# Attention scores computed a second time with keys on partitions, the minus maximum as contraction rows

## The chip, the cores and the metric

One core of one Trainium2 chip. The metric is the device time of one execution of the whole program, in microseconds (us), as the median of several runs. TensorE (PE) multiplies and transposes into PSUM, VectorE (DVE), ScalarE (ACT) and GpSimd (POOL) work on tiles, SyncE (SP) issues the DMAs. Each engine executes its own instructions in order and waits on semaphores.

## What is computed

```python
x = x + 0.5 * ffn(layernorm(x))      # 16 experts, gate, shared expert
x = x + attention(layernorm(x))
x = x + 0.5 * ffn(layernorm(x))
# attention: 4096 tokens, 256 features, H = 16 heads of D = 16, chunks of T = 128 tokens (C = 32)
s_intra = einsum('bhctd,bhcsd->bhcts', q, k) * scale
intra = einsum('bhcts,bhcsd->bhctd', softmax(s_intra), v)
k_means, v_means = k.mean(axis=3), v.mean(axis=3)          # one mean per chunk
s_inter = where(causal, einsum('bhctd,bhjd->bhctj', q, k_means) * scale, -inf)
inter = einsum('bhctj,bhjd->bhctd', softmax(s_inter), v_means)
out = (intra + inter) @ wo.T + bo
```

## The kernel before

Three stages run one after the other: `ffn`, `attention`, `ffn`. Only attention is changed. It works through 8 blocks of 512 tokens, each of four chunks of 128 tokens (n is the number of a chunk, j its place in the block b, s = b % 2 the buffer). For each engine a function `chunk` writes out by hand the order of its instructions; `loop_last` runs `body`, two blocks, with the first and the last one unrolled.

A block is prepared in pieces, woven into the four chunks of the block before: `piece(k)` of TensorE projects queries and keys (j = 0, `project`, L1646 on), makes the means' keys and values and the values (j = 1) and transposes x of the block after next (j = 3). Projections are made with operands split in two fp32r parts, three products each (`split3`, L115). ScalarE copies the high part of each result (L1329, L1332, L1338), VectorE forms the low part (L1449, L1454). SP stores queries and keys to HBM (L1214, L1220) and loads them back stacked: 96 rows, of three terms by two heads by 16 features (L1226, L1236), so that one matmul gives the split product for two heads. `QE` is the query stack of a block, `KB` the key stack, [rows, chunk, pair of heads, head in the pair, key].

A chunk has four groups i of four heads. `scores` (L1679): two matmuls into one of two banks `S`, queries on partitions, 2 x 128 keys and heads along the row. VectorE takes the maximum over keys (L1484) and subtracts it (L1488), ScalarE exponentiates (L1343), TensorE transposes the four 128 x 128 matrices into a turn bank (`turn`, L1703), ScalarE copies them to SBUF (`evacuate`, L1320), and `products` (L1727) multiplies them with the values; a column of ones in the values gives the sum for the division. The scores against means (`inter_scores` L1695, mask and maximum L1495 and L1499, GpSimd's subtraction L1290, exponential L1349, `inter_turn` L1710, `inter_products` L1719) run for all heads at once, once a chunk. `heads` (L1511) divides and adds both; `heads_turn` (L1735) and `output` (by L115) project the result, and VectorE adds the residual (L1532).

PSUM has eight banks: two of scores, four turn banks, one for the means (`IB`) and one for the products (`OB`). `take` (L1631) makes TensorE wait until the last user of a turn bank has been read; `turn_bank` gives banks by a use's number modulo four. In chunk n TensorE turns group 0, turns the means' probabilities, turns the heads of chunk n-1, and then alternates products of n with scores of n+1.

The SP queue is one order too (L1240 on): per block the store of y, the load of x two blocks ahead, `store(b + 1)` and `load(b + 1)`.

## Time and profile before

| | us |
|---|---|
| median of 3 runs | 2246.43 |
| runs | 2239.82 to 2257.17 |
| profiled execution, its time | 2249.48 |
| its span, first to last instruction | 2247.7 |
| mean granted TensorE clock | 0.926 |

The profiled execution is one run; all rows below are from it, with times in us from the start of its span. Attention occupies about 835 to 1420 us of it. A group of instructions shows its busy time and the mean duration in ns; matmuls are pipelined, so groups overlap by their run-out, and the time that a group costs is the distance from its start to the next one's. Idle time before an instruction is put down to the instruction that released it.

### The profile page before, as it was taken

The page shows a single profiled execution, that of the slowest core. Times are in us where ns is not written, and L with a number is a line of the kernel's source. Part 1 is how long each engine was busy: PE and PEld are TensorE (multiplying, and loading weights), DVE is VectorE, ACT ScalarE, POOL GpSimd, SP SyncE. Part 2 cuts the span into 40 slices and gives each one's busy share as a digit, 9 for nine tenths or more (in the row PEclk, how much of TensorE's full clock was granted, in tenths as well). Part 3 has the DMA queues.
Part 4 walks back from the last instruction along what each step waited for, and adds up shares of the span by engine and source line. Part 5 has one row for each costly group of instructions (what it writes and reads, how often), then busy time and mean ns, then how long its engine had stood idle before and what let it go on. Part 6 is the DMA issues. An engine that isn't in the chain of part 4 may idle for free. (4 is left out here: it accounts for less than half of the span.)

```text
span 2247.7 us, 36936 instructions
## 1 busy us (share of the span) xinstructions
PE 2028.8 (90%) x12628; PEld 1794.1 (80%) x12628; DVE 1508.8 (67%) x3068; ACT 846.2 (38%) x1450; POOL 454.4 (20%) x346
## 2 busy tenths in 40 slices
PE   5997999999999946898898989499979999999997
PEld 4886888888888845888788888478868888888886
DVE  6773767777777636766777768577557777776763
ACT  6332333333333313443544445443323333333332
POOL 0001123232323241011010110000103232323232
PEclk9999999999999977777888889599989999999998
DMA  7322444444545324344234430552234443545441
GB/s 251 71 28 39 127 120 115 118 113 113 119 114 118 95 61 104 94 113 99 71 65 106 113 97 17 169 136 29 38 112 120 114 118 108 127 106 123 107 125 19
DMA packets 150600, 226.53 MB, mean 101 GB/s; under 512 B 23456, under 2 KB 97760, under 8 KB 150240
## 3 DMA queue, kind: packets, MB, share of 16 engines
q1 hardware_dynamic: 117472, 182.16, 29.3%
q0 software_dynamic: 33024, 43.01, 11.4%
q8 instruction: 63, 1.03, 0.2%
q14 instruction: 41, 0.34, 0.1%
HBM read 170.06 MB, written 63.44 MB: 104 GB/s over the span
## 5 line engine op out<-in xcount | busy, mean ns | idle before, releaser
L115 PEld LDWEIGHTS f_e_o<-f_w_part,f_e_h_part 128*128 128x128 f32 x3072 | 406.6, 190 | 29.8 <-DVE f_e_h_part L384 8.9
L115 PE MATMUL f_e_o<-f_w_part,f_e_h_part 128*128 128x256 f32 x3072 | 415.1, 285 | 7.6 <-DVE f_e_h_part L384 7.6
L115 PE MATMUL f_e_g<-f_xth,f_w_part 128*128 128x512 f32 x1024 | 371.9, 404 | 20.9 <-PEq L141 20.9
L361 ACT ACTIVATE f_e_gelu<-f_e_g 128x512 f32<-128x512 f32 x256 | 153.9, 601 | 613.4 <-PE f_e_g L115 613.4
L115 PE MATMUL f_e_u<-f_xth,f_w_part 128*128 128x512 f32 x1024 | 360.6, 393 | 0.0
L368 DVE TENSOR_TENSOR f_e_h<-f_e_gelu,f_e_u 128x512 f32<-128x512 f32 x256 | 175.4, 685 | 258.9 <-ACT f_e_gelu L361 169.4
L994 DVE TENSOR_TENSOR f_w_part<-f_w_raw,f_w_part 128x768 fp32r<-128x768 f32 x248 | 236.3, 953 | 70.1 <-ACT f_w_part L953 70.1
L115 PEld LDWEIGHTS f_e_g<-f_xth,f_w_part 128*128 128x128 f32 x1024 | 193.9, 189 | 57.9 <-issue 21.3
L115 PEld LDWEIGHTS f_e_u<-f_xth,f_w_part 128*128 128x128 f32 x1024 | 192.9, 188 | 43.9
L953 ACT ACTIVATE f_w_part<-f_w_raw 128x768 fp32r<-128x768 f32 x248 | 209.4, 844 | 27.4 <-DMA f_w_raw<-in_expert_w 27.3
L115 PE MATMUL f_e_g<-f_xtl,f_w_part 128*128 128x512 f32 x512 | 203.2, 397 | 0.0
L115 PE MATMUL f_e_u<-f_xtl,f_w_part 128*128 128x512 f32 x512 | 200.1, 391 | 0.0
L384 DVE TENSOR_TENSOR f_e_h_part<-f_e_h,f_e_h_part 128x512 fp32r<-128x512 f32 x256 | 177.3, 693 | 8.8
L914 POOL DMA_INDIRECT f_gathered<-table,f_index x120 | 123.6, 1030 | 264.2 <-DVE f_index L326 235.8
L924 POOL DMA_INDIRECT x_after_ffn<-f_e_out,f_index x60 | 105.7, 1761 | 279.5 <-ACT f_e_out L966 247.6
L924 POOL DMA_INDIRECT out<-f_e_out,f_index x60 | 106.0, 1767 | 274.7 <-ACT f_e_out L966 261.0
L1727 PEld LDWEIGHTS at_heads_ps<-at_v,at_probs_t 128*128 128x128 f32 x1024 | 149.3, 223 | 0.6
L1727 PE MATMUL at_heads_ps<-at_v,at_probs_t 128*128 128x17 f32 x1024 | 147.3, 279 | 0.0
L1320 ACT ACTIVATE at_probs_t<-at_turn 128x512 f32<-128x512 f32 x128 | 76.0, 593 | 156.3 <-PE at_turn L1703 155.3
L1290 POOL TENSOR_TENSOR at_inter<-at_inter,at_inter_max 128x512 f32<-128x512 f32 x32 | 33.6, 1049 | 460.5 <-DVE at_inter_max L1499 460.5
L375 DVE CAST f_e_h_part<-f_e_h 128x512 fp32r<-128x512 f32 x256 | 112.8, 440 | 8.8
L115 PEld LDWEIGHTS f_s_o<-f_w_part,f_s_h_part 128*128 128x128 f32 x768 | 99.7, 190 | 20.1 <-DVE f_s_h_part L384 9.1
(208 smaller groups left out, 3320.3 us busy)
## 6 DMA issues: line engine op xcount, KB each, us to landing
f_w_raw<-in_expert_w SPq DMA_DIRECT2D x248, 384.0 KB, 3.1
at_q_stack<-q_rows SPq DMA_DIRECT2D x24, 512.0 KB, 8.4
at_k_stack<-k_rows SPq DMA_DIRECT2D x192, 64.0 KB, 6.5
table<-f_p_xn SPq DMA_DIRECT2D x16, 512.0 KB, 4.5
q_rows<-at_q_part SPq DMA_DIRECT2D x32, 256.0 KB, 2.4
k_rows<-at_k_part SPq DMA_DIRECT2D x32, 256.0 KB, 2.6
f_p_x<-in_x SPq DMA_DIRECT2D x8, 512.0 KB, 5.5
x_after_ffn<-f_s_y POOLq DMA_DIRECT2D x8, 512.0 KB, 6.0
```

Of the source, the lines that this page charges most:

```text
L115: ins = pe.matmul(out, lhs[a], rhs[b], start=first and n == 0, stop=last and n == 2, skip_group_check=True)
L361: self.nc.scalar.activation(self.GEL[u % 2][:], self.GP[u % 2][:], ACT.Gelu).then_inc(self.gelu_done, 1)
L368: dve.tensor_tensor(self.HF[u % 2][:], self.GEL[u % 2][:], self.UP[u % 2][:], ALU.mult).then_inc(self.hf_ready, 1)
L375: ins = engine.tensor_copy(self.HP[u % 2][0][:], self.HF[u % 2][:])
L384: engine.tensor_tensor(self.HP[u % 2][1][:], self.HF[u % 2][:], self.HP[u % 2][0][:].bitcast(F32), ALU.subtract).then_inc(self.ready, 1)
L914: pool.indirect_dma_start(XG[q][:, t, :], None, table, bass.IndirectOffsetOnAxis(IDX[q][:, t:t + 1], 0)).then_inc(gathered[q], 16)
L924: pool.indirect_dma_start(acc, bass.IndirectOffsetOnAxis(IDX[q][:, t:t + 1], 0), EO[q][:, t, :], None, compute_op=ALU.add).then_inc(scatte ...
L953: nc.scalar.activation(W[0][:, place(u), :], WR[:, u % RAW, :], ACT.Copy).then_inc(w_hi, 1)
L994: dve.tensor_tensor(W[1][:, place(u), :], WR[:, u % RAW, :], W[0][:, place(u), :].bitcast(F32), ALU.subtract).then_inc(w_lo, 1)
L1290: pool.tensor_tensor(SI[:], SI[:], IM[:].unsqueeze(2).broadcast_to([P, H, NC]), ALU.subtract).then_inc(sem["isub_ready"], 1)
L1320: nc.scalar.activation(out, in_, ACT.Copy).then_inc(sem[done], 1)
L1727: ins = pe.matmul(OB[:, h * (HD + 1):(h + 1) * (HD + 1)], PT[i % 2][:, q * P:(q + 1) * P], V[s][:, j, h, :], start=True, stop=True)
```

## The change

The scores are computed twice. `scores` fills a single bank `S` two chunks ahead, and only its maximum is used: VectorE writes minus the maximum of every query and head (`maximum`), then splits it in a high and a low part (`maximum_parts`). TensorE transposes these 128 x 32 numbers (`shift_turn`), ScalarE copies them to SBUF (`shift`), and SP writes them with four DMAs into rows 96 to 99 of the query stack (`load_shift`). Rows 96 to 99 of the key stack hold, once and for all, a one for the head of the pair to which the row belongs (`own_pair`, `pairs_marked`). `scores_turned` then computes, for each head, keys on partitions and queries along the row, contraction 100: the score less its maximum, in one of two banks `ST`. ScalarE exponentiates from PSUM to SBUF (`probs`), and the products use this directly. The subtraction, the four turns and the four evacuations are gone. The turn banks are three; the block's pieces are moved: values and means at j = 0, x two blocks ahead at j = 1, queries at j = 2 and keys at j = 3, both two blocks ahead, and the stores and loads of SP with them.

In TensorE's functions and order (removed lines are left out in the three orders of `chunk`):

```diff
+            def shift_turn(n):
+                pe.wait_ge(sem["max_lo"], n + 1)
+                t_ = take(TURN_SHIFT, "mt_ready", n + 1)
+                pe.transpose(t_[0:4 * PAIRS, 0:P], MP[:].rearrange("q k a p -> q (k a p)").bitcast(F32),
+                             con["ident"]).then_inc(sem["mt_mm"], 1)
+
+            def scores_turned(n, j, s, i):
+
+                at_least(pe, sem["exp_ready"], 4 * n + i - 1)
+                if i == 0:
+                    pe.wait_ge(sem["shift_loaded"], 64 * (n + 1))
+                for q in range(4):
+                    h = 4 * i + q
+                    ins = pe.matmul(ST[i % 2][:, q * P:(q + 1) * P], KB[0:SHIFTED, j, h // 2, h % 2, :],
+                                    QE[s][0:SHIFTED, h // 2, j * P:(j + 1) * P], start=True, stop=True)
+                ins.then_inc(sem["st_mm"], 1)
...
+                if nxt:
+                    scores_turned(n + 1, j1, s1, 0)
+                products(n, b, j, s, 0)
+                if far:
+                    scores(n + 2, b2, j2, s2, 0)
+                if nxt:
+                    scores_turned(n + 1, j1, s1, 1)
+                if far:
+                    scores(n + 2, b2, j2, s2, 1)
                 if not start:
                     heads_turn(n - 1)
+                inter_turn(n)
+                products(n, b, j, s, 1)
                 piece(0)
+                if far:
+                    scores(n + 2, b2, j2, s2, 2)
+                if not start:
+                    output(n - 1)
                 if nxt:
+                    scores_turned(n + 1, j1, s1, 2)
+                inter_products(n, b, j, s)
+                products(n, b, j, s, 2)
+                if far:
+                    scores(n + 2, b2, j2, s2, 3)
+                piece(1)
                 if nxt:
                     if j == TPB - 1:
                         pe.wait_ge(sem["km_ready"], DC * (b + 2))
+                    inter_scores(n + 1, j1, s1)
+                    scores_turned(n + 1, j1, s1, 3)
+                products(n, b, j, s, 3)
                 piece(2)
+                if far:
+                    shift_turn(n + 2)
                 piece(3)
```

Of ScalarE's:

```diff
+            def probs(n, r, i):
+                act.wait_ge(sem["st_mm"], 4 * n + i + 1)
+
+                at_least(act, sem["pv_mm"], 4 * (n - 2) + i + 1)
+                nc.scalar.activation(PT[r][i][:], ST[i % 2][:], ACT.Exp, scale=SCALE).then_inc(sem["exp_ready"], 1)
+
+            def shift(n):
+                act.wait_ge(sem["mt_mm"], n + 1)
+                at_least(act, sem["shift_loaded"], 64 * n)
+                copy(MT[:], TB[TURN_SHIFT][0:4 * PAIRS, 0:P], "mt_ready")
...
+                if nxt:
+                    probs(n + 1, r, 0)
+                    probs(n + 1, r, 1)
                 if not start:
                     heads_high(n - 1)
+                inter_turned(n)
                 piece(0)
                 if nxt:
+                    probs(n + 1, r, 2)
                 piece(1)
                 if nxt:
+                    probs(n + 1, r, 3)
+                if nxt:
                     inter(n + 1)
                 piece(2)
+                if far:
+                    shift(n + 2)
                 piece(3)
+                if j == 0 and not last:
+                    nm.root(act, b + 2, s)
```

Of VectorE's:

```diff
+            def maximum(n, i):
                 dve.wait_ge(sem["s_mm"], 4 * n + i + 1)
-                dve.tensor_reduce(MX[:, i, :], s4, AX_X, ALU.max).then_inc(sem["max_ready"], 1)
-                dve.wait_ge(sem["max_ready"], 4 * n + i + 1)
-
-                at_least(dve, sem["pt_mm"], 4 * (n - 1) + i + 1)
-                dve.tensor_tensor(PB[:, i], s4, MX[:, i, :].unsqueeze(2).broadcast_to([P, 4, P]),
-                                  ALU.subtract).then_inc(sem["sub_ready"], 1)
+                if i == 0:
+                    at_least(dve, sem["max_lo"], n)
+                dve.tensor_reduce(NM[:, :, 2 * i:2 * i + 2].rearrange("q a p -> q p a"),
+                                  S[:].rearrange("q (p a k) -> q p a k", a=2, k=P), AX_X, ALU.max,
+                                  negate=True).then_inc(sem["max_ready"], 1)
+
+            def maximum_parts(n):
+
+                dve.wait_ge(sem["max_ready"], 4 * (n + 1))
+                at_least(dve, sem["mt_mm"], n)
+                dve.tensor_copy(MP[:, 0], NM[:]).then_inc(sem["max_hi"], 1)
+                dve.wait_ge(sem["max_hi"], n + 1)
+                dve.tensor_tensor(MP[:, 1], NM[:], MP[:, 0].bitcast(F32), ALU.subtract).then_inc(sem["max_lo"], 1)
...
+                if far:
+                    maximum(n + 2, 0)
+                    maximum(n + 2, 1)
                 if not start:
                     heads_low(n - 1)
+                if far:
+                    maximum(n + 2, 2)
                 piece(0)
                 if j:
                     output(n - 1, j - 1, s, i)
                 elif not start:
                     output(n - 1, TPB - 1, 1 - s, i)
+                inter_heads(n)
+                piece(1)
+                if far:
+                    maximum(n + 2, 3)
+                    maximum_parts(n + 2)
                 if nxt:
+                    inter(n + 1)
                 heads(n)
                 piece(2)
                 piece(3)
+                if not last:
+                    if j == 0:
+                        statistics(b + 2, s, i + 2)
+                        norm(b + 2, s)
+                    if j == 1:
+                        x_means(b + 2)
```

Of SP's:

```diff
+            def load_shift(n):
+                b, j = n // TPB, n % TPB
+                sp.wait_ge(sem["mt_ready"], n + 1)
+                at_least(sp, sem["st_mm"], 4 * (n - 2 * TPB + 1))
+                for r in range(4):
+                    sp.dma_start(QE[b % 2][STACK + r:STACK + r + 1, :, j * P:(j + 1) * P].bitcast(F32),
+                                 MT[r * PAIRS:(r + 1) * PAIRS, :].bitcast(F32)).then_inc(sem["shift_loaded"], 16)
+
+            store_q(0)
+            store_k(0)
+            load_q(0)
+            for j in range(TPB):
+                load_k(0, j)
+            load_x(2)
+            store_q(1)
+            for n in range(2):
+                load_shift(n)
+            for n in range(NC):
+                b, j = n // TPB, n % TPB
+                if n + 2 < NC:
+                    load_shift(n + 2)
+                if j == 0:
+                    if b:
+                        sp.wait_ge(sem["y_ready"], TPB * b)
+                        sp.dma_start(out_v[:, (b - 1) * TPB:b * TPB, :],
+                                     Y[(b - 1) % 2][:]).then_inc(stored[(b - 1) % 2], 16)
+                    if b + 1 < NB:
+                        store_k(b + 1)
+                        load_q(b + 1)
                 if b + 1 < NB:
-                    store(b + 1)
-                    load(b + 1)
+                    if j == 0:
+                        load_k(b + 1, 0)
+                    if j < TPB - 1:
+                        load_k(b + 1, j + 1)
+                if j == 2 and b + 3 < NB:
+                    load_x(b + 3)
+                if j == 3 and b + 2 < NB:
+                    store_q(b + 2)
```

## Rows read from the trace of the kernel before

**Rows 1.** Windows: stretch, us, busy us by engine, PEclk, DMA share, GB/s.
```profile
903.30:1326.00 422.70, 376.59 (x2329) 350.51 (x2329) 290.62 (x618) 192.38 (x330) 50.84 (x48) 0.80 0.36 89
1357.10:1399.80 42.70, 39.69 (x321) 37.22 (x321) 36.01 (x69) 24.25 (x46) 4.19 (x4) 0.99 0.06 20
```

**Rows 2.** TensorE's waits, 900 to 1420: total us, times, longest.
```profile
PE at_turn L1735 <- DVE at_k_part L1454: 21.4, 7, 3.4
PE at_turn L1735 <- DVE at_v L1462: 9.4, 7, 1.4
PE at_turn L1735 <- DVE at_xt_part L1435: 7.0, 5, 1.5
PE at_turn L1735 <- DVE at_heads L1519: 6.7, 11, 1.3
PE at_turn L115 <- DVE at_xt_part L1435: 4.0, 5, 0.8
...
PE at_inter_ps L1695 <- DVE at_inter_heads L1508: 2.7, 5, 0.5
```

**Rows 3.** Timeline of TensorE, after two of its gaps: start, us.
```profile
1187.19 0.64 PE L1735 MATMUL at_turn<-const_ident,at_heads 128*128 128x128 f32 x2 [3.05 <-DVE at_k_part L1454]
...
1193.35 0.77 PE L1688 MATMUL at_scores<-at_k_stack,at_q_stack 96*128 96x256 f32 x2
...
1201.05 0.40 PE L1688 MATMUL at_scores<-at_k_stack,at_q_stack 96*128 96x256 f32 x2
...
1209.17 0.44 PE L1735 MATMUL at_turn<-const_ident,at_heads 128*128 128x128 f32 x2 [1.30 <-DVE at_v L1462]
...
1218.06 0.40 PE L1688 MATMUL at_scores<-at_k_stack,at_q_stack 96*128 96x256 f32 x2
```

**Rows 4.** Timeline of TensorE, a chunk of the last block at full clock.
```profile
1367.78 0.44 PE L1735 MATMUL at_turn<-const_ident,at_heads 128*128 128x128 f32 x2 [0.57 <-DVE at_heads L1519]
...
1368.06 0.60 PE L1703 MATMUL at_turn<-const_ident,at_probs 128*128 128x128 f32 x4
...
1368.49 1.01 PE L1719 MATMUL at_inter_ps<-at_v_means_by_head,at_inter_t 128*128 128x68 f32 x8
...
1371.77 1.11 PE L1695 MATMUL at_inter_ps<-at_k_means_by_head,at_q 128*128 128x256 f32 x4
...
1372.53 1.05 PE L115 MATMUL at_turn<-at_w_part,at_heads_t 128*128 128x256 f32 x6
...
1378.45 0.44 PE L1735 MATMUL at_turn<-const_ident,at_heads 128*128 128x128 f32 x2 [0.56 <-DVE at_heads L1519]
```

**Rows 5.** Timeline of TensorE, one projection at full clock.
```profile
1181.38 1.65 PE L115 MATMUL at_turn<-at_xt_part,at_w_part 128*128 128x512 f32 x6
```

**Rows 6.** Timeline, the means' scores from TensorE to ScalarE.
```profile
890.78 1.11 PE L1695 MATMUL at_inter_ps<-at_k_means_by_head,at_q 128*128 128x256 f32 x4
...
891.92 0.69 DVE L1495 TENSOR_TENSOR at_inter<-at_inter_ps,const_causal 128x512 f32<-128x512 f32 x1 [0.78 <-PE at_inter_ps L1695]
...
893.41 1.05 POOL L1290 TENSOR_TENSOR at_inter<-at_inter,at_inter_max 128x512 f32<-128x512 f32 x1 [10.38 <-DVE at_inter_max L1499]
...
895.55 0.61 ACT L1349 ACTIVATE at_inter_probs<-at_inter 128x512 f32<-128x512 f32 x1
```

**Rows 7.** Groups by form, 903 to 1326, VectorE and ScalarE: busy us, mean ns.
```profile
L1484 DVE TENSOR_REDUCE at_max<-at_scores 128x4 f32<-128x512 f32 x96 | 65.8, 685 | 17.9 <-PE at_scores L1688 17.6
...
L1471 DVE TENSOR_SCALAR at_k_means<-at_turn,at_bias_col 128x32 f32<-128x32 f32 x12 | 2.4, 242 | 0.0
...
L1320 ACT ACTIVATE at_heads_t<-at_turn 128x256 fp32r<-128x256 f32 x24 | 9.2, 384 | 29.9 <-PE at_turn L1735 29.9
...
L1329 ACT ACTIVATE at_q<-at_turn,at_bias_col 128x512 f32<-128x512 f32 x12 | 8.2, 686 | 21.9 <-PE at_turn L115 21.9
```

**Rows 8.** SP's issues in its timeline, and the landing times of q_rows' DMAs.
```profile
1117.20 1.80 SPq L1214 DMA_DIRECT2D q_rows<-at_q_part  x4
...
DMA to landing us min/median/max: 2.0/2.7/11.7
```

More of the change, by code:

```diff
@@ L1359, in heads_high @@
                 at_least(act, sem["y_mm"], n)
[L1360 removed]
+                copy(OT[0][:].rearrange("p c t -> p (c t)"), TB[TURN_HEADS][:, 0:D], "ot_hi")
             def chunk(n, j, s, b, final, start, last):
                 nxt = not (final and j == TPB - 1)
+                far = not (final and j >= TPB - 2)
+                r = (j + 1) % 2
                 def piece(k):
[L1366 to L1374 removed]
@@ L1414, in _ @@
                 x_high(1, c)
-            for i in range(3):
-                probs(0, i)
+            for g in range(DC):
+                queries(1, 1, g)
+            for g in range(DC):
+                keys_high(1, g)
+            shift(0)
+            shift(1)
+            for i in range(4):
+                probs(0, 0, i)
             inter(0)
@@ L1576, in chunk @@
                 piece(3)
-                if nxt:
-                    scores(n + 1, 3)
-                piece(4)
-                if j == 1 and not last:
-                    statistics(i + 1, b + 2, s)
-                if j == 2 and not last:
-                    nm.scale(dve, b + 2, s)
-                if j == 2 and not last:
-                    for t in range(TPB):
-                        norm(b + 2, s, t)
+                if not last:
+                    if j == 0:
[3 more added lines that the diff above has]
+                        x_means(b + 2)
             def body(i, last):
@@ L1628, in _, with take @@
         def _(pe):
-            pending = [None] * 4
-            def take(use, freed, value):
-                bank = turn_bank(use)
+            pending = [None] * 3
+            def take(bank, freed, value):
                 if pending[bank]:
@@ L1765, in chunk @@
-                turn(n, 0)
-                inter_turn(n)
+                    if j == 0 and not final:
+                        if k in V_PIECE:
+                            values(b + 1, V_PIECE.index(k))
+                        else:
+                            (key_means, value_means)[MEANS_PIECE.index(k)](b + 1)
+                    if not last:
+                        if j == 1 and k in X_PIECES:
+                            x_turn(b + 2, X_PIECES.index(k))
+                        if j in (2, 3) and k in PART_PIECE:
+                            project(b + 2, j - 2, PART_PIECE.index(k))
@@ L1826, in _ @@
                 x_turn(1, c)
-            for i in range(4):
-                scores(0, 0, 0, 0, i)
+            for k in range(2):
+                for g in range(DC):
+                    project(1, k, g)
+            for n in range(2):
+                for i in range(4):
+                    scores(n, 0, n, 0, i)
+                shift_turn(n)
             pe.wait_ge(sem["km_ready"], DC)
             inter_scores(0, 0, 0)
+            pe.wait_ge(sem["pairs_marked"], 1)
+            for i in range(4):
+                scores_turned(0, 0, 0, i)
             loop_last(pe, half, body)
```

347 lines of the change are left out of this document (145 added, 202 removed).

## The prediction, made before the change was run

> **What bounds the kernel now.** The page's slices of the span, read first, show the granted clock full in both FFN stages and lower in the middle, in attention. The windows come next: over six blocks of attention (422.7 us, 24 chunks, 17.6 us a chunk) TensorE is busy 89% at a mean granted clock of 0.80, VectorE 69%, ScalarE 46%; over the last four chunks, which prepare no further block, the clock is 0.99 and a chunk takes 10.7 us [rows 1]. So TensorE bounds this stage, in two ways: its work, and its clock. The waits say where it idles, per block of four chunks: 21.4/7 = 3.06 us behind the keys' remainder, 9.4/7 = 1.34 behind the values, 7.0/5 = 1.40 and 4.0/5 = 0.80 behind the transposed x, one 6.7/11 = 0.6 for the heads, 2.7/5 = 0.54 for the bank of the means' scores: 7.7 us [rows 2]. Almost all of it comes at the start of a chunk, where heads_turn needs a bank or the heads of the chunk before. The stall has a second price. After the 3.05 us gap that ends at 1187.19 a pair of score matmuls takes 0.77 us, and only at 1201.05, 13.9 us after the resumption, 0.40 us again [rows 3]: TensorE runs at the lower of its two levels (1.2 against 2.4 GHz) for the first 13.9 us after the gap, which costs 13.9/2 = 6.9 us of work.
>
> Work of a block at full speed: 422.7 less 6 x 7.7 idle less 0.20 x 422.7 = 84.5 of lower clock leaves 292 us, 48.7 us a block. A plain chunk has 9.7 us of it: 1367.78 to 1378.45 is 10.67, less about 1.0 of idle and run-out [rows 4]. The pieces for later blocks are the other 10 us.
>
> **The change, part by part.**
>
> TensorE, the turned scores. Per chunk 16 transposes of probabilities go; start to start four of them take 1368.49 - 1368.06 = 0.43 us at full clock, 0.11 each [rows 4]. In come 16 fp32r matmuls, 100 rows by 128 stationary columns, 128 moving columns. No row of before has an fp32r matmul with so few moving columns. Below: 0.11 as the transposes, with the same two shapes, so nothing changes. The nearest row is the pair at 256 columns, 0.40 at full clock with its run-out [rows 3]; half the columns cannot be dearer if the rate stays. Above: the price of a plain f32 matmul, which is two instructions; at 256 columns one takes (1372.53 - 1371.77)/4 = 0.19, so about 0.14 at 128 by taking the mean with the transposes' 0.11, hence 0.28 for a matmul [rows 4]. That would be 16 x 0.17 = 2.7 us more a chunk. I take 0.11, and keep 0.28 for a rival. One more transpose a chunk (the maxima) is 0.15. The other matmuls are the same in number and are only moved.
>
> The Trainium skill, TensorE: Matmul & The Clock Gate, section "Back-to-back issue gap", gives about 81 ns for a sustained pair of weight load and 128-column matmul. By it, an estimate from that page, the turned scores would be 16 x 0.03 = 0.5 us a chunk cheaper than the transposes and the whole 15 us lower; the transposes here, of the same two shapes, run at 0.11, so the sum stays with the row.
>
> VectorE. Four subtractions a chunk go (128x512 from PSUM, as the reduction of 0.685 us [rows 7]): 2.8 us. In come two operations of 128x32, by the 242 ns row of that width [rows 7]. It is not the bound at 69% and loses work, so this counts 0. ScalarE. Four evacuations of 128x512 go, 2.4 us, one copy of 32x128 comes: below the 0.384 of 128x256 and over half of it [rows 7], say 0.27. At 46% busy this counts 0 too, except where it lies in a chain, below.
>
> The shared bank S. scores(n+2, 1) now waits for the maximum of part 0: 0.69 on VectorE against 0.4 of turned scores between. About 0.3 us a chunk, half of that hidden when the clock is low; parts 2 and 3 have more than 0.8 us between. I take 0.3.
>
> The order at the end of a chunk is what decides. shift_turn(n+2) is TensorE's last instruction of a chunk but for piece 3, and the next chunk's first instruction, scores_turned of the same n+2 (in the next chunk's own counting n+1), waits for shift_loaded, that is for the four DMAs that put these very maxima into rows 96 to 99 of the query stack. TensorE's queue is in order: behind this wait stand the products, the scores and all else. The chain from the end E of inter_scores in the same chunk: VectorE adds the mask and takes the maximum; GpSimd subtracts, done 894.46 - 891.89 = 2.6 us after E; ScalarE's exponential, 0.61, is queued before the shift's copy, so 3.2 [rows 6]; VectorE is 0.25 later than in those rows, since maximum 3 (0.69) and the two small operations now stand before the mask: 3.45; the copy 0.27: 3.7; SP issues four DMAs, 1.80 us for four, the last one starting at 1.35: 5.1; and a DMA lands no sooner than 2.0 us after issue, median 2.7 for large ones (the new ones are 4 KB each, I take 2.2) [rows 8]: 7.3 us after E. TensorE meanwhile, at full clock: next group starts 0.36 before E, turned scores 0.43, products 0.8, transpose 0.15, run-out 0.2: done at E + 1.2. So 6.1 us of idle in a chunk with no piece. Pieces: j = 0 has values (as many columns as a projection, 1.65 less 0.16 of run-out = 1.49 [rows 5]) and value means, about 0.75: 6.1 - 2.2 = 3.9. j = 1 has a transpose of x, 0.45, and its 0.59 copy in ScalarE's queue before the shift: 6.2. j = 2 a projection 1.49, but two ScalarE copies of 0.686 [rows 7] before the shift: 6.0. j = 3 the projection and one copy: 5.3. Sum 21.4 us a block, 5.4 a chunk. Least: without the detour over the exponential, 0.15 + 0.3 + 0.1 + 1.35 + 2.0 = 3.9. Most: with a landing behind key loads (4 us more).
>
> What goes: the six present gaps (7.7 a block). heads_turn now comes two groups later, projections wait for no x of the moment, values come in the j = 0 chunk. I count them all as gone.
>
> The clock: each of four gaps a block is longer than those that cost 13.9 us at the lower clock, so each costs 6.9; four a block, 27.6. Bounds: today's loss of 14 a block (B below) to never regaining the higher level (C).
>
> Steady block after: 48.7 + 4 x 0.15 + 21.4 + 4 x 0.3 + 27.6 = 99.5 us against 70.45. Six blocks: +174 us. The next six chunks (1326 to 1399.8, 73.8 us before) after: 9.7 + 0.15 + 5.9 + 0.3 + 6.9 = 23 each, 138: +64. Prologue: the second projection falls in the 10 us in which TensorE waits for keys, but two chunks' maxima over one bank and the first shifts come before the first turned scores; estimate +5. SP's new order (loads of keys split by chunk, x and the query store moved) makes no wait that PE sees: after the shift of j = 0 it issues one store, four key stores, three query and twelve key loads, which by 0.45 each (1.80/4 [rows 8]) with gaps is some 12 us, shorter than a chunk of 25. If a chunk were 11 us it would be late. Total +243: 2249.5 + 243 = 2492.5 on the profiled execution (span 2247.7), which stands 3 us over the median of 2246.4; so 2490.
>
> **Rivals.**
> A. Same stall, turned scores at the f32 price: 2.7 us more a chunk, falling in the part at full clock, 31 chunks: +84, 2574. For: no row shows fp32r below 256 moving columns. Against: at 256 and 512 it is one pass.
> B. The stall is there, but shorter or without the extra lower clock (the loss stays at today's 14 us a block): block 48.7 + 0.6 + 21.4 + 1.2 + 14 = 86, +93; the six chunks 9.9 + 5.9 + 0.3 + 3.5 = 19.6, +44; +5: +142, 2388. For: after the 1.30 us gap that ends at 1209.17 score matmuls take 0.40 again at 1218.06, 9 us later and not 14 [rows 3]. Against: the new gaps are longer than any in the stage.
> C. The full clock never comes back in the stage: a chunk is 2 x 12.3 + 4.6 = 29.2, about 4.3 over forecast: +134, 2624.
> D. The other side: the shift rows land before TensorE asks. Then block 48.7 + 0.6 + 1.2 = 50.5 at full clock, -120; six chunks of 10.2, -13; +5: -128, 2121. It decides where the copy, four issues and landing (3.7 us at least) fit between shift_turn and the next instruction; there at most 0.75 us (piece 3 of j = 0) stands. Were a piece of 4 us there, it would hold.
> E. The parts cancel, within 1%: only by a stall under 1 us a chunk.
>
> **How the numbers follow.** Forecast 0.53, A 0.25, B 0.10, C 0.06, D 0.04, E 0.02. Time 2490. Range 2385 to 2620: down to B, up past A; C and D are out. This kernel's measurement can tell about 1% from no change: faster 0.04, within 1% 0.02, slower 0.94.
>
> **What would show it.** Right: in the profile after, TensorE's longest wait is the turned scores' line on a DMA into the query stack, about 30 times 4 to 6.5 us; attention chunks near 25 us; VectorE and ScalarE less busy; granted clock below 0.8 in this stage; FFN stages as before. The turned scores' group of four start to start 0.45 at full clock (A: about 1.1). Wrong: no such wait, or chunks near 11 to 13 us; or gaps with a clock that stays up (B).

## Result, and the profile after

The kernel after takes 2519.39 us (median of 4 runs, 2502.86 to 2538.41) against 2243.97 (4 runs, 2239.82 to 2257.17) of the kernel before on the same chip: a ratio of 1.122, interval 1.112 to 1.131. It is slower by 275 us in the medians. The profiled execution is the fastest of the four: 2502.86 us, its span 253.4 us longer than before's, and the trace accounts for that.

The page of the kernel after: span, busy time by engine, and the slices of TensorE's busy share and granted clock.

```profile
span 2501.1 us, 36951 instructions
...
PE 2172.1 (87%) x12660; PEld 1929.2 (77%) x12660; DVE 1449.6 (58%) x3005; ACT 783.0 (31%) x1354; POOL 454.4 (18%) x346
...
PE   5997999999999367877877877858997999999997
...
PEclk9998999999999665666666666559998999999999
```

Attention (slices 14 to 27 now) is both idle and slow: TensorE's digits fall to 7 and 8, the clock's to 6 and 5. The FFN stages show the digits they had. VectorE and ScalarE do less than before, 1449.6 against 1508.8 us and 783.0 against 846.2, and this buys nothing, as neither bounds the stage.

TensorE's two largest waits in attention, 880 to 1700 us, of the kernel after: total, times, longest. They answer to [rows 2].

```profile
PE at_scores_t L1757 <- DMA at_q_stack<-at_minus_max_t: 150.4, 30, 6.2
PE at_scores L1740 <- DVE at_minus_max L1533: 10.4, 6, 6.5
```

In the steady chunks the six old kinds of gap are gone. One new one has taken their place, 30 times, 5.0 us each. The second line is the prologue's.

Windows of the kernel after, columns as in [rows 1]: chunks 1 to 24 (with pieces), then four of the last plain chunks.

```profile
940.30:1518.30 578.00, 454.00 (x2352) 425.06 (x2352) 241.40 (x558) 142.74 (x256) 52.18 (x48) 0.67 0.26 65
1540.60:1634.00 93.40, 74.15 (x324) 70.88 (x325) 28.56 (x60) 16.62 (x32) 4.19 (x4) 0.50 0.05 15
```

The first line is 578.0 us where [rows 1] had 422.7 for the same 24 chunks: +155. The clock is 0.67 instead of 0.80, and 124 us are idle instead of 46. The second stands against the plain chunks of [rows 1]: 23.35 us a chunk instead of 10.7, at a clock of 0.50, that is the lower level throughout, where before it was 0.99. For the six chunks this is 133 against 73.8 us: +59. The rest is ahead of chunk 1, which starts at 940.34 instead of 903.3: +37. After the last chunk nothing changed. 155 + 59 + 37 = 251 of the 253.4.

The end of a chunk j = 0 in the timeline of the kernel after: start, duration, engine, operation.

```profile
1222.74 1.11 PE L1764 MATMUL at_inter_ps<-at_k_means_by_head,at_q 128*128 128x256 f32 x4
...
1224.39 0.69 DVE L1549 TENSOR_TENSOR at_inter<-at_inter_ps,const_causal 128x512 f32<-128x512 f32 x1
...
1225.88 1.05 POOL L1327 TENSOR_TENSOR at_inter<-at_inter,at_inter_max 128x512 f32<-128x512 f32 x1 [23.56 <-DVE at_inter_max L1553]
...
1226.40 0.27 PE L1747 MATMUL at_turn<-const_ident,at_minus_max_part 128*32 128x128 f32 x1
...
1226.97 0.63 ACT L1395 ACTIVATE at_inter_probs<-at_inter 128x512 f32<-128x512 f32 x1 [2.01 <-POOL at_inter L1327]
...
1227.50 0.25 ACT L1361 ACTIVATE at_minus_max_t<-at_turn 32x128 fp32r<-32x128 f32 x1
...
1227.78 2.69 SPq L1257 DMA_DIRECT2D at_q_stack<-at_minus_max_t  x4
...
1231.64 0.66 PE L1757 MATMUL at_scores_t<-at_q_stack,at_k_stack 100*128 100x128 f32 x4 [4.10 <-DMA at_q_stack<-at_minus_max_t]
```

Read it as a chain. The transposed maxima are there at 1226.67, and ScalarE copies them at 1227.50 only, behind the exponential that waits for GpSimd. SP's four issues take 2.69 us (0.67 each), and the last DMA lands 1.2 us after they end; TensorE resumes at 1231.64, having run out of work at 1227.54. The other three starts of the same block:

```profile
1160.99 1.12 PE L1757 MATMUL at_scores_t<-at_q_stack,at_k_stack 100*128 100x128 f32 x4 [5.50 <-DMA at_q_stack<-at_minus_max_t]
1184.49 1.12 PE L1757 MATMUL at_scores_t<-at_q_stack,at_k_stack 100*128 100x128 f32 x4 [5.84 <-DMA at_q_stack<-at_minus_max_t]
1207.62 1.12 PE L1757 MATMUL at_scores_t<-at_q_stack,at_k_stack 100*128 100x128 f32 x4 [5.30 <-DMA at_q_stack<-at_minus_max_t]
```

4.10 + 5.50 + 5.84 + 5.30 = 20.7 us a block. From 1136.15, the start one block earlier, to 1231.64 are 95.5 us (the mean of the six blocks is 578.0/6 = 96.3).

What a turned matmul costs, from the timeline of the kernel after at full clock: a group of four, and what starts behind it.

```profile
1219.46 0.56 PE L1757 MATMUL at_scores_t<-at_q_stack,at_k_stack 100*128 100x128 f32 x4
...
1219.86 1.06 PE L1782 MATMUL at_inter_ps<-at_v_means_by_head,at_inter_t 128*128 128x68 f32 x8
```

0.40 us for four, 0.10 each: no dearer than the transposes of [rows 4].

The prologue of the kernel after, TensorE and one row of VectorE:

```profile
880.66 2.90 PE L115 MATMUL at_turn<-at_xt_part,at_w_part 128*128 128x512 f32 x6 [1.45 <-ACT at_q_part L1372]
885.01 2.90 PE L115 MATMUL at_turn<-at_xt_part,at_w_part 128*128 128x512 f32 x6 [1.45 <-ACT at_q_part L1372]
...
892.73 4.42 DVE L1668 CAST at_k_stack<-at_own_pair 4x8192 fp32r<-4x8192 f32 x1
897.19 0.69 DVE L1533 TENSOR_REDUCE at_minus_max<-at_scores 128x4 f32<-128x512 f32 x1
897.93 0.79 PE L1740 MATMUL at_scores<-at_k_stack,at_q_stack 96*128 96x256 f32 x2 [6.50 <-DVE at_minus_max L1533]
899.51 0.79 PE L1740 MATMUL at_scores<-at_k_stack,at_q_stack 96*128 96x256 f32 x2 [0.79 <-DVE at_minus_max L1533]
```

Both halves of a projection use one bank now (`PART_PIECE` (0, 2), and `TURN_PIECE` gives bank 2 for both), so each waits 1.45 for its evacuation. VectorE copies the pair marks into the key stack, 4.42 us for four partitions, ahead of the first maxima. Then eight groups of scores go through the one bank S, one each 1.58 us.

### The profile page after: what moved, and what is told of

It reads as the page before. It is cut to its first block and busy times, and to the rows that moved or that the text cites. A ratio compares the mean times of both kernels' runs of the same rounds, so it can differ in the third digit from the quotient of the medians.

```text
span 2501.1 us, 36951 instructions
## 1 busy us (share of the span) xinstructions
PE 2172.1 (87%) x12660; PEld 1929.2 (77%) x12660; DVE 1449.6 (58%) x3005; ACT 783.0 (31%) x1354; POOL 454.4 (18%) x346
## 5 line engine op out<-in xcount | busy, mean ns | idle before, releaser
L1533 DVE TENSOR_REDUCE at_minus_max<-at_scores 128x4 f32<-128x512 f32 x128 | 88.6, 692 | 319.6 <-PE at_scores L1740 319.6
L1757 PE MATMUL at_scores_t<-at_q_stack,at_k_stack 100*128 100x128 f32 x512 | 118.5, 375 | 150.4 <-DMA at_q_stack<-at_minus_max_t 150.4
L1757 PEld LDWEIGHTS at_scores_t<-at_q_stack,at_k_stack 100*128 100x128 f32 x512 | 108.3, 286 | 165.9 <-DMA at_q_stack<-at_minus_max_t 89.6
L1794 PEld LDWEIGHTS at_heads_ps<-at_v,at_probs_t 128*128 128x128 f32 x1024 | 199.3, 289 | 1.4 <-issue 1.4
L1794 PE MATMUL at_heads_ps<-at_v,at_probs_t 128*128 128x17 f32 x1024 | 197.9, 333 | 1.4 <-DVE at_heads L1573 1.4
L1384 ACT ACTIVATE at_probs_t<-at_scores_t 128x512 f32<-128x512 f32 x128 | 76.4, 597 | 383.2 <-PE at_scores_t L1757 382.9
```

The source lines that it names most:

```text
L1384: nc.scalar.activation(PT[r][i][:], ST[i % 2][:], ACT.Exp, scale=SCALE).then_inc(sem["exp_ready"], 1)
L1533: dve.tensor_reduce(NM[:, :, 2 * i:2 * i + 2].rearrange("q a p -> q p a"), S[:].rearrange("q (p a k) -> q p a k", a=2, k=P), AX_X, ALU.max ...
L1757: ins = pe.matmul(ST[i % 2][:, q * P:(q + 1) * P], KB[0:SHIFTED, j, h // 2, h % 2, :], QE[s][0:SHIFTED, h // 2, j * P:(j + 1) * P], start= ...
L1794: ins = pe.matmul(OB[:, h * (HD + 1):(h + 1) * (HD + 1)], PT[j % 2][i][:, q * P:(q + 1) * P], V[s][:, j, h, :], start=True, stop=True)
```

## The experiments

Each kernel ran on one chip beside the kernel before, whose medians in the four series are 2239.3 to 2250.2 us. Differences below are between medians; ratios are to the kernel before of the same series. The series ran on different chips, so where two kernels come from different series, the ratios are the safer comparison.

**No shift rows.** The wait and the four rows are taken out of the turned scores of the kernel after; minus the maximum is left out of the exponent.

```diff
-                if i == 0:
-                    pe.wait_ge(sem["shift_loaded"], 64 * (n + 1))
-                    ... KB[0:SHIFTED, ...], QE[s][0:SHIFTED, ...]
+                    ... KB[0:STACK, ...], QE[s][0:STACK, ...]
```

> The changed kernel, but the turned scores contract over 96 rows only and wait for no DMA; the shift rows are still made and written, and nothing reads them. So the minus maximum is left out of the softmax. Theory (the wait for the shift rows costs its idle and, by the lower clock after it, as much again): all 30 waits and the lower clock go; blocks of about 50 us against 95.5, in all about 2150 (2120 to 2200). Rival (the turned matmuls or the single bank of scores slow the stage by themselves): the waits go but chunks stay above 15 us, 2300 or more.

Measured: 2366.0 us, ratio 1.055 (1.051 to 1.059). The wait is gone and 153 us with it, where the expectation had about 2150 us; 122 remain over the kernel before that the prediction's rival D had no room for. TensorE's longest wait, 940 to 1500, in this kernel:

```profile
PE at_scores L1741 <- DVE at_minus_max L1534: 33.9, 18, 5.2
```

and its window of 300 us inside attention:

```profile
1050.00:1350.00 300.00, 268.66 (x1497) 254.31 (x1496) 153.89 (x365) 89.36 (x163) 33.91 (x31) 0.71 0.33 85
```

One part is a wait that the old stall covered: TensorE waits for the bank S while VectorE normalises x at the end of a chunk j = 0 (4.0 us) before it takes the maximum. But in the same 300 us the kernel before was busy 268.07 us at a clock of 0.82, and this one is busy as long, 268.66, at 0.71. Idle time does not tell the two apart.

**Filled.** The kernel after with 24 matmuls of 512 columns into S, results unused, behind the last piece of each chunk: work in place of idle time.

```diff
                 piece(3)
+                if far:
+                    for _ in range(24):
+                        pe.matmul(S[:], W[0][:, 0, 0, 0:P], W[0][:, 0]..., start=True, stop=True)
```

> The changed kernel with 24 fp32r matmuls of 512 columns (about 5.2 us at full clock) put behind the last piece of each chunk, where TensorE would idle for the shift rows; they write the score bank after its last reading, and their result is overwritten. Theory (about half of the loss is the lower clock that follows each gap): TensorE stays at full clock, a chunk takes its 12.4 us of work and 6 to 6.5 of fill and rest, 19 us against 23.9, in all about 2370 (2330 to 2400), although TensorE does more. Rival (the lower clock has nothing to do with the gap): the clock stays near its share of now, the time 2520 or above, by up to 24 more dummy matmuls at half rate.

Measured: 2414.9 us, ratio 1.077 (1.073 to 1.081): 104 us less than after, though TensorE has more to do; the expectation's range (2330 to 2400) was just missed. Its window of the same stretch:

```profile
1050.00:1350.00 300.00, 288.20 (x1680) 259.98 (x1680) 136.63 (x316) 82.79 (x148) 28.57 (x26) 0.87 0.27 70
```

The clock is 0.87 instead of 0.67. So a large part of after's loss is clock and not idle time. These were long fp32r matmuls in place of idle time; that their kind could matter as much as their being there was seen later.

**The chain, two links.** First ScalarE's copy of the shift ahead of the means' exponential, then one DMA instead of four:

```diff
+                if far:
+                    shift(n + 2)
                 if nxt:
                     inter(n + 1)
                 piece(2)
-                if far:
-                    shift(n + 2)
```

```diff
-                for r in range(4):
-                    sp.dma_start(QE[b % 2][STACK + r:STACK + r + 1, ...], MT[r * PAIRS:(r + 1) * PAIRS, :]...)
+                sp.dma_start(QE[b % 2][STACK:SHIFTED, ...], MT[:]...)
```

> The changed kernel with ScalarE's copy of the transposed maxima ahead of the exponential of the means' scores and of piece 2. Theory (that exponential, with GpSimd's subtraction before it, stands in the chain to the shift rows): the gap falls from 5.0 us by 1 to 2 us, the lower clock stays, in all 30 to 60 less than the changed kernel, 2460 to 2490. Rival (the chain is set by the DMAs alone): no change, within 10 of the changed kernel.

> The changed kernel with the four DMAs of a chunk's shift rows put into one of 16 KB. Theory (SP's issue time of four DMAs, 2.69 us in the profile after, stands in the chain): three issues of 0.64 go, the gap falls by about 1.9 us, in all about 60 less, 2460. Rival (a single DMA with 32 pieces on one queue lands that much later): the gap stays at 5.0 us and the time at 2520.

Measured: 2493.6 us, ratio 1.110 (1.104 to 1.116), and 2483.2, 1.107 (1.102 to 1.112). The waits for the shift rows in 880 to 1700 fell from 150.4 to 120.5 and to 116.3 us, 30 times each. Both links are on the path; both are smaller than the whole wait, and the single DMA gave 1.1 us a gap where 1.9 was expected. In the timeline of the first ScalarE's copy now precedes the exponential:

```profile
1220.61 0.27 ACT L1361 ACTIVATE at_minus_max_t<-at_turn 32x128 fp32r<-32x128 f32 x1 [4.00 <-PE at_turn L1747]
1220.78 0.61 ACT L1395 ACTIVATE at_inter_probs<-at_inter 128x512 f32<-128x512 f32 x1
```

In that of the second the one issue takes 0.64:

```profile
1213.95 0.64 SPq L1256 DMA_DIRECT2D at_q_stack<-at_minus_max_t  x1
1216.27 0.52 PEld L1756 LDWEIGHTS at_scores_t<-at_q_stack,at_k_stack 100*128 100x128 f32 x4 [2.91 <-DMA at_q_stack<-at_minus_max_t]
```

The single DMA starts TensorE 2.32 us after its issue; the fourth of four did so 1231.64 - 1229.80 = 1.84 us after its own. So three issues saved are worth 1.1 us a chunk, not 3 x 0.67. The 26 and 36 us gained are about the waits' 30 and 34; with runs of one kernel up to 24 us apart, nothing that the clock gave back can be seen.

**Turned scores late.** All of the computation is kept. In TensorE's order the turned scores of chunk n + 1 move behind the products of group 2 of chunk n, so that their wait finds the rows landed, and ScalarE's copy moves ahead as above (the other groups and their exponentials follow behind it):

```diff
-                if nxt:
-                    scores_turned(n + 1, j1, s1, 0)
                 products(n, b, j, s, 0)
...
                 inter_products(n, b, j, s)
+                if nxt:
+                    scores_turned(n + 1, j1, s1, 0)
                 products(n, b, j, s, 3)
```

> The changed kernel with the turned scores of the next chunk moved into the second half of the chunk, some 6 us of other work behind the transpose of the maxima that they need, and ScalarE's copy of the maxima ahead of the means' exponential; all the work is kept. Theory (the wait for the shift rows is a matter of order alone): that wait falls below 15 us in all, from 150. What is left are VectorE's waits that the run without shift rows showed (4 us once a block while VectorE normalizes x, and about 1 us a chunk at the single score bank), some of it covered by the new order: 2230 to 2320. Rival (the DMAs land too late for any place in the next chunk): waits of 2 us or more a chunk stay, 2400.

Measured: 2365.0 us, ratio 1.053 (1.046 to 1.061): 154 less than after. No wait for the shift rows is left, which settles that the stall is a matter of order; and the result is that of the kernel without the rows. It is also above the expected 2230 to 2320. TensorE's longest wait here is for S behind VectorE's norm (10 times, 29.7 us). Its window:

```profile
1050.00:1350.00 300.00, 267.99 (x1517) 254.96 (x1517) 158.44 (x366) 91.51 (x165) 31.42 (x30) 0.72 0.33 84
```

**The prologue.** The same with the marks copied by GpSimd, and two banks for the projections of blocks 0 and 1:

```diff
-            dve.tensor_copy(KB[STACK:SHIFTED]..., OP[STACK:SHIFTED, :]...)
+            pool.tensor_copy(KB[STACK:SHIFTED]..., OP[STACK:SHIFTED, :]...)
+def part_bank(b, g):
+    return (2, 1)[g] if isinstance(b, int) and b < 2 else TURN_PIECE[PART_PIECE[g]]
```

> e5 with the marks of the key stack written by GpSimd ahead of the means instead of by VectorE ahead of the maxima (4.42 us), and the projections of the first two blocks in two turn banks by turns instead of one. Theory (the prologue lost 31 us against the kernel before, some 6.5 of it behind the marks and 8 or more behind the single bank): 12 to 20 us less than e5. Rival (the loads of the first keys set the prologue's end): within 5 of e5.

Measured: 2349.8 us, 15 less than without: two fifths of the prologue's 37.

**Gaps or something else?** Two kernels take away what gaps remain, by `norm` moved on VectorE to the middle of j = 1: one without the shift rows (minus the maximum left out), with the second group of scores also moved behind the turns of the heads, and one with everything computed, built on the last one.

```diff
                 if far:
                     maximum(n + 2, 2)
+                if j == 1 and not last:
+                    norm(b + 2, s)
                 piece(0)
...
                     if j == 0:
                         statistics(b + 2, s, i + 2)
-                        norm(b + 2, s)
```

> The run without shift rows (2366; the minus maximum is left out of the softmax) with two gaps taken away: VectorE's normalization of x moved from the end of chunk j = 0 into chunk j = 1, and the second score group put behind the two turns. Theory (the clock there, 0.7 with TensorE 90% busy, is lowered by the gaps of 1 and 4 us that are left): the gaps go, the clock rises above 0.9 in the stage, 2150 to 2220. Rival (this mixture of instructions holds the clock down without any gap): the clock stays near 0.7 and the time falls only by the idle, 8 x 5 us: 2310 to 2340.

> e6 with the normalization of x in chunk j = 1 instead of at the end of j = 0; all the work is kept. Theory: no wait of TensorE above 1 us stays in the steady blocks, the clock is full, blocks of 52 us against 70.5 before: 2110 to 2170, faster than both kernels. Rival (the clock stays low even so): 2240 to 2280.

Measured: 2305.5 us, ratio 1.026 (1.020 to 1.033), and 2318.8, ratio 1.033 (1.027 to 1.039). The first is what its rival had forecast; the second lies above its theory (2110 to 2170) and its rival (2240 to 2280) alike. The theory that only gaps hold the clock down falls in both. Windows of the first, three stretches:

```profile
1050.00:1350.00 300.00, 288.29 (x1693) 271.24 (x1692) 170.41 (x405) 96.85 (x183) 37.75 (x36) 0.74 0.34 88
1071.00:1096.00 25.00, 24.84 (x107) 23.72 (x107) 13.63 (x34) 6.32 (x14) 3.54 (x2) 0.50 0.65 145
1400.00:1440.00 40.00, 39.25 (x176) 37.95 (x174) 15.97 (x35) 8.64 (x17) 2.48 (x3) 0.50 0.05 15
```

TensorE is busy 96% of the 300 us, more than in the kernel before (89%), and the clock is 0.74 instead of 0.82. In 25 us in a row it is busy all but 0.16 and stays at the lower level. In the plain chunks it is busy 98% at 0.50, where [rows 1] show 93% at 0.99. So the clock of this kernel is low without a gap in front; kind and order of the instructions both differ from before.

**Transposes as matmuls, in the kernel before.** The nearest suspect is what replaced the 16 transposes of a chunk. In the kernel before they are therefore written as fp32r matmuls of the same shapes against an fp32r identity; the probabilities are rounded to fp32r.

```diff
-                    ins = pe.transpose(t_[:, q * P:(q + 1) * P], PB[:, i, q, :], con["ident"])
+                    ins = pe.matmul(t_[:, q * P:(q + 1) * P], PR[:, i, q, :], IR_[:], start=True, stop=True)
```

> The kernel before with one thing changed: its 16 transposes of probabilities a chunk are fp32r matmuls of the same shape (128 x 128 stationary probabilities, 128 moving columns of the identity), so the probabilities are rounded to fp32r. Order, waits and banks are those of before. It asks why the runs without gaps keep a clock of 0.75 where the kernel before holds 0.99 in its last chunks. Theory M (short fp32r matmuls in place of transposes let the clock fall without a gap): the clock over the last four chunks falls from 0.99 to 0.6 or less, these chunks take 14 us or more against 10.7, the whole is 60 to 150 above the kernel before. Theory G (only gaps lower it): the last chunks stay at 10.7 and 0.99, the whole within 20 of the kernel before.

Measured: 2335.0 us, ratio 1.037 (1.035 to 1.040), +85 us. TensorE's gaps within a block are those of [rows 2] (3.1, 1.3, 1.4 and 0.8 us); a block takes 78.6 us instead of the 71.7 of the same stretch before. The window of its plain chunks, which answers to the second line of [rows 1]:

```profile
1443.00:1482.00 39.00, 39.00 (x173) 37.92 (x173) 19.51 (x36) 12.42 (x23) 2.10 (x2) 0.50 0.04 14
```

and one of these chunks in the timeline, for [rows 4]:

```profile
1453.65 0.63 PE L1739 MATMUL at_turn<-const_ident,at_heads 128*128 128x128 f32 x2
1453.94 1.09 PE L1707 MATMUL at_turn<-at_ident_r,at_probs_r 128*128 128x128 f32 x4
...
1471.48 0.63 PE L1739 MATMUL at_turn<-const_ident,at_heads 128*128 128x128 f32 x2
```

TensorE is busy for all of 39.00 us, and the granted clock is 0.50. A chunk takes 1471.48 - 1453.65 = 17.8 us where [rows 4] had 10.67. On TensorE this experiment changes the kind of these matmuls and nothing else, with the order kept (the exponential now writes to a buffer of its own, and one wait of VectorE and one of ScalarE move with it). It shows that the exchange costs clock. Two things are exchanged at once, though, transposing for multiplying and f32 for fp32r; which of them counts is not separated here.

The Trainium skill, TensorE: Matmul & The Clock Gate, section "Part 4: PE-mode transpose", says that the full clock does not engage for transposes, since they do not count as busy in the same way. By that, writing them as matmuls would have helped. Here the plain chunks had 0.99 with 22 transposes each among the matmuls (four of them in 0.43 us, [rows 4]), and 0.50 with 16 of the 22 written as matmuls. For this mixture page and measurement differ, and the measurement decides. How a stretch of transposes alone would be clocked no run here shows.

**Rows of zeros.** Whether it is the 100 rows of contraction, a part of the array left dark: the kernel of all work with `norm` moved, its turned scores over 128 rows, rows 100 to 127 zero on both sides.

> e8 with the turned scores contracted over all 128 rows instead of 100; rows 100 to 127 of both stacks are zero, so nothing else changes. Theory R (the rows that a matmul leaves unused count against the clock): the clock in the steady blocks rises from 0.76 by 0.05 or more, the time falls by 25 or more from 2319. Rival (rows do not count, or zero rows do not): within 10 of e8.

Measured: 2324.9 us, ratio 1.034 (1.032 to 1.036), as with 100 rows (1.033). Rows of zeros change nothing; whether rows with data would is not tested.

**Turned scores as f32.** The same kernel with both operands read as f32, so that every turned matmul becomes two instructions, as each product is:

```diff
-  KB[0:SHIFTED, ...], QE[s][0:SHIFTED, ...]
+  KB[0:SHIFTED, ...].bitcast(F32), QE[s][0:SHIFTED, ...].bitcast(F32)
```

> e8 with the operands of the turned scores read as f32 instead of fp32r, each matmul then two instructions; the contents and everything else are the same. It measures the price that rival A of the prediction feared, and asks whether the short fp32r matmuls alone keep the clock down. Price by the rows of before: about 0.28 us a matmul at full clock against 0.11, 2.7 us of work a chunk more. Theory M2 (f32 matmuls hold the clock up as the transposes did): the clock in the steady blocks rises above 0.85, and of the 2.7 us most is won back: 2290 to 2360, beside 2319 for e8. Rival (the clock stays at 0.76): 2.7/0.76 x 32 = 114 more, 2430.

Measured: 2299.7 us, ratio 1.027 (1.024 to 1.030): 19 us less than with fp32r by the medians, some 14 by the ratios (1.027 against 1.033), though each costs 0.22 us instead of 0.10, some 60 us of work more over the 32 chunks. The same 300 us as before, first of the kernel with fp32r:

```profile
1050.00:1350.00 300.00, 278.91 (x1644) 264.91 (x1644) 168.92 (x394) 97.27 (x176) 34.97 (x32) 0.75 0.33 87
```

and of the one with f32:

```profile
1050.00:1350.00 300.00, 286.20 (x1951) 274.61 (x1950) 173.95 (x402) 99.93 (x181) 38.08 (x36) 0.85 0.39 97
```

0.85 against 0.75. More work of the other kind is done sooner. But f32 does not bring the clock of the transposes back. Plain chunks, first with fp32r and then with f32, four of each:

```profile
1375.00:1452.20 77.20, 72.06 (x322) 69.98 (x321) 28.80 (x59) 16.58 (x32) 4.19 (x4) 0.50 0.05 14
1374.10:1448.00 73.90, 71.38 (x377) 69.15 (x376) 25.57 (x53) 16.10 (x31) 4.19 (x4) 0.62 0.05 14
```

0.62 instead of 0.50, and still far from the 0.99 of [rows 1]. The type is a part of it and not all.

**A better kernel before.** If gaps and the lower clock behind them cost the kernel before as much as [rows 3] say, moving its waiting steps should pay without the change. `heads_turn` and the first piece move behind the second turn and the means' products, and ScalarE's and VectorE's halves with them:

```diff
                 turn(n, 0)
                 inter_turn(n)
-                if not start:
-                    heads_turn(n - 1)
-                piece(0)
                 turn(n, 1)
...
                 inter_products(n, s)
+                if not start:
+                    heads_turn(n - 1)
+                piece(0)
```

> The kernel before with the transpose of the last chunk's heads (and piece 0) moved behind turn 1 and the means' products, on TensorE, ScalarE and VectorE alike. It asks whether the gaps that the change was to remove can be had without it. Theory (these gaps are a matter of order, and the clock follows them): the three gaps a block at this transpose, 3.06 + 1.34 + 1.40, shrink to about 1 us each with new ones of 0.5 behind the evacuations; the clock rises above 0.85, the whole 20 to 80 faster, 2160 to 2220. Rival (the new waits behind the evacuations cost as much): within 1% of before.

Measured: 2214.5 us, ratio 0.981 (0.976 to 0.987), faster than both kernels. Two windows of 1050 to 1350 can be compared, this kernel's below and before's, which was busy 268.07 at 0.82:

```profile
1050.00:1350.00 300.00, 282.96 (x1793) 264.19 (x1791) 219.38 (x457) 145.11 (x253) 36.98 (x35) 0.81 0.34 86
```

What was gained is idle time, 15 of 300 us. The clock did not rise in this stretch with it, as the expectation had hoped. In the plain chunks it even fell, though no instruction changed its kind. Four of them:

```profile
1321.60:1372.90 51.30, 48.30 (x323) 45.88 (x322) 36.45 (x68) 24.01 (x45) 4.19 (x4) 0.80 0.04 13
```

The clock is 0.80 where [rows 1] have 0.99, with TensorE busy 94% instead of 93%, and a chunk takes 12.8 us instead of 10.7. The new order wins in the blocks and gives a part back here. So order moves the clock too, and not by way of gaps alone.

## Why the prediction came out where it did

The time, 2490, is within 1.2% of the median and 0.5% of the profiled execution; of its steps some held and some missed, and the misses cancelled.

**The stall: held.** Place, cause and size were as worked out: 20.7 us a block where 21.4 was forecast, by j 4.10, 5.50, 5.84, 5.30 against 3.9, 6.2, 6.0, 5.3. The four experiments on the chain bear it out: without the rows, or asked for late, it goes; its two named links give 1.0 and 1.1 us. Within it one term was mis-sized, the four issues: 2.69 us, not the 1.80 of [rows 8], 0.67 each and not 0.45. From the end of the means' scores (1223.85) the chain took 7.8 us instead of 7.3 (the landing, 1.84 against 2.2, was quicker), and TensorE ran out of work 3.7 us after that end where 3.4 was reckoned.

**The shared bank: nothing where 0.3 a chunk was forecast.** In the 24 steady chunks TensorE idled 0.9 us in all ahead of these matmuls. **The price of a turned matmul: held**, 0.10, so rival A (0.28 each) fell. **VectorE, ScalarE and SP's order: held**; no wait of TensorE names them in the steady blocks.

**The clock: size nearly right, cause half wrong.** The prediction put all of the loss on gaps, 6.9 us for each. A block measures 95.5 us; less 48.7 + 0.6 of work and 20.7 + 0.2 of idle that is 25.3 of clock, against 27.6. The 48.7 itself took the 0.20 of lower clock from the whole stretch, idle time included; taken from the busy 376.6 us it is 75 instead of 84.5, and the work 50.2 a block. The window after gives the same size by itself: 0.33 of 454.0 busy us is 25.0 a block. But the step "the clock comes back 13.9 us after a gap", at 6.9 us a gap, was read from one gap, with the 9 us of rival B beside it. The same trace has a case in which it fails. After the gap of 1.30 us that ends at 1276.71 TensorE keeps the full level, and it falls to the lower one at 1286.3 with no idle time above 0.24 us in front. The first matmuls behind the gap, the last idle time ahead of the fall, and two windows of the kernel before, up to the fall and behind it:

```profile
1276.71 0.44 PE L1735 MATMUL at_turn<-const_ident,at_heads 128*128 128x128 f32 x2 [1.30 <-DVE at_v L1462]
...
1286.27 1.11 PE L1710 MATMUL at_turn<-const_ident,at_inter_probs 128*128 128x128 f32 x4 [0.24 <-ACT at_inter_probs L1349]
...
1276.70:1286.30 9.60, 9.35 (x77) 8.96 (x77) 8.34 (x22) 7.13 (x11) 1.05 (x1) 0.99 0.09 26
1286.30:1299.00 12.70, 12.59 (x54) 11.72 (x55) 8.17 (x22) 4.95 (x9) 0.22 (x1) 0.50 0.12 32
```

Busy 97% at full clock, then busy 99% at half. So a part of the loss before was no price of gaps either. And in the plain chunks after, the full level never came back: that is rival C's state. The forecast of 23 us a chunk met the 23.35 measured by luck, because 2.4 us more of clock (18.6 us of work at the lower level, half of it lost, against 6.9) stood against a wait 1.1 us shorter, 0.6 less work and 0.3 for S. And had the stall been taken out, the prediction's 2121 (rival D) would have been far off: the kernels without it take 2366 and 2365, with further gaps taken out as well 2305 and 2319. Two causes were missing in D: gaps that the stall had covered (S behind VectorE's norm above all), worth 31 us with all work kept and 60 without the rows, and a clock that is low without gaps. The exchange of transposes for fp32r matmuls is shown as a cause of the second: by itself it costs the kernel before 85 us. How much of the some 180 us between 2305 and 2121 it makes up in the kernel after, beside the new order and the prologue, is not shown.

**The prologue: +5 forecast, +37 measured.** The prediction looked at the first shifts and at the keys' load and overlooked three things that the diff shows: one bank for both halves of a projection, the marks' copy on VectorE ahead of the first maximum (4.42 us), and eight groups one by one over S at 1.58 us. Undoing the first two gave back 15.

**The sum.** Forecast +174, +64, +5; measured +155, +59, +37. The errors cancel to within 10 us.

**Open.** Why short fp32r matmuls hold the clock down where transposes of the same shapes do not, and f32 matmuls do less, the runs do not say; nor why it falls without a gap in the kernel before, and in its plain chunks by a new order alone. They show kind and order and not the mechanism. An f32 matmul in place of the transposes of the kernel before, which would separate the type from the transposing, wasn't tried. How the kernel after's loss of clock, 25.3 us a block, divides between stall and kind can't be told by adding, since the two act on each other: filling the stall raised the clock to 0.87, with fp32r matmuls too, though of 512 columns. A kernel after with short matmuls of another kind from the start, and its stall kept, wasn't tried.

## What to carry to other kernels

When an operand is passed by DMA, write down the whole chain (what stands ahead of the producer's copy in its queue, the issues one by one, the landing), here 5 to 7 us, and put that much of the consumer's work between the request and the use; moving the use gave back 154 us here. When one kind of matmul is exchanged for another at the same price, or their order is changed, read the granted clock of a stretch afterwards even where TensorE is busy all the time, and don't forecast a clock from the gaps alone or from how the old mixture behaved. And before a rewrite, try to move the steps that wait: the kernel before gains 1.9% by order alone.

## What the runs showed of the hardware that was not expected

- A TensorE busy for 39.00 of 39.00 us at a granted clock of 0.50, the lower level; the same chunks with transposes for the 16 fp32r matmuls had 0.99.
- Doubling the instructions of a step (f32 for fp32r, 0.22 us for 0.10) shortened the kernel by 14 to 19 us, the clock going from 0.75 to 0.85 in the same 300 us, and from 0.50 to 0.62 in the plain chunks.
- The same instructions in another order had a clock of 0.80 instead of 0.99 in the plain chunks, with TensorE about as busy (94% and 93%).
- The 128-column fp32r matmul with its weight load runs at 0.10 us at full clock, the transpose at 0.11. The Trainium skill, TensorE: Matmul & The Clock Gate, section "Back-to-back issue gap", gives 81 ns for such a pair; neither kind reached it here.
- Copying to 4 partitions of 8192 elements takes VectorE 4.42 us, where the reduction of 128 partitions of 512, twice the elements, takes 0.69: few partitions do not make it cheap.
- A 4 KB DMA from SBUF into one partition costs SP 0.67 us to issue where the stores of [rows 8] take 0.45; one DMA of 16 KB costs 0.64 and, counted from its own issue, lets TensorE start 2.32 us later, where the last of the four takes 1.84.
